# GpSimd takes the rotary sums and the keys' rest, the early loads change queues, and every engine's order is written anew

## The chip, the cores and the metric

The kernel runs on the 8 cores of one Trainium2 chip. Each core has a matrix engine (TensorE), a vector engine (VectorE), an engine for activation functions and copies (ScalarE), a general engine (GpSimd) and one that mostly issues transfers (SyncE); ScalarE issues transfers too. Every core takes 2 of the 16 sequences and works alone. The metric is the time on the device, in microseconds, of the slowest core.

## The reference

A block of cross attention and a feed-forward part with a mixture of experts, each behind a layer norm without weights; 16 sequences of 256 tokens, 256 features.

```python
def attention(query, key_value, kv_mask, w_q, w_k, w_v, w_out):   # 16 heads of 16, 4 key and value heads
    Q, K, V = query @ w_q, key_value @ w_k, key_value @ w_v         # split into heads
    Q, K = rope(Q), rope(K)             # [x1 cos - x2 sin, x1 sin + x2 cos]
    scores = where(mask, Q @ K.T / 4, lowest)                       # per head
    return (softmax(scores) @ V) @ w_out

def feed_forward(x):
    xc = silu(conv3(x) @ pw_w.T + pw_b)                             # depthwise, causal, 3 taps
    x1 = x + xc
    rw = softmax of the two largest of (x1 @ router_w.T + router_b), zero elsewhere   # 8 experts
    moe = sum_e rw[e] * silu(x1 @ expert_w[e].T + expert_b[e])
    h = rmsnorm(x1 + moe @ out_w.T + out_b) * norm_w
    return h + (gelu(h @ down_w.T + down_b) @ up_w.T + up_b)

x = x + attention(layernorm(x), ctx, ...)
x = x + feed_forward(layernorm(x))
```

## The kernel before

A core holds its 2 sequences (`s`) as 4 tiles (`i`) of 128 tokens, two to a sequence, and keeps all weights and results on the chip. The work goes tile by tile through three stages that overlap. The **beginning**: layer norm statistics (`ln1_stats`), subtraction of the mean (`centre`), transposes of x (`x_turn`), projections (`kv`, `q_proj`), the rotary step for keys and queries (`rope_k_part`, `rope_q_part`), a split of the result into a rounded part and its rest (`k_first` and `k_rest`, `q_first` and `q_rest`), and transposes of both (`k_turn`, `q_turn`), which ScalarE and VectorE copy into `kz` and `q_pair` (`k_pack0`, `k_pack1`, `q_pack`). **Attention**: `scores` makes 8 products of queries and keys for a tile, VectorE takes the row maxima of each (`maxima`); they are negated, transposed (`max_turn`) and brought into spare rows of `q_pair` by a copy and a small transfer (`max_rows`); `scores_T` makes the scores again, transposed and with the maximum subtracted; ScalarE takes the exponential (`exp_chunk`); `values` multiplies by V. Then the **feed-forward part**, in which `experts` has 16 steps of seven products of 512 columns.

The expert weights are used in two parts as well: ScalarE casts a quarter of them to the rounded part (`experts_first`, 4 times, `w_hi`), GpSimd subtracts (`experts_rest`, 8 times, `w_lo`).

A rotary step is two products with tables, `rk1` and `rk2` or `rq1` and `rq2`, and a sum of the first with the second, its halves swapped. In the kernel before all three are VectorE's, and the sums end `rope_k_part` and `rope_q_part`.

The order on every engine is written out by hand: the table `AT` gives each step of each tile a beat, each engine goes through the beats from 0 up, and at each beat issues what stands there. Engines wait for each other by semaphores alone, so a beat is a place in an order, not a time; an instruction that waits holds up everything behind it on its engine. `keep_warm` are products without use between the others, `WARM` says how many at each place; 18 more stand at the start.

```python
def due(step, beat):
    return [i for i, at in enumerate(AT[step]) if at == beat]
```

At the start SyncE issues x and the context of both sequences and waits for three of ScalarE's transfers before it issues the late weights and the experts' weights. ScalarE issues the masks, the weights of keys and values, the keys' table, the query weights and the queries' table, in this order. GpSimd's `wk_permute` and ScalarE's `wq_permute` rearrange the weights once they are there.

Of the kernel before, what the change touches and what calls it, by code (L numbers as in the profile page):

```python
# [9 lines left out]
F32R = mybir.dt.float32r  # L10
# [18 lines left out]
HALF = DH // 2  # L29
# [22 lines left out]
WARM = (3, 3, 23, 8, 2, 4, 1)  # L52
# [6 lines left out]
for _name, _size in W_SIZES:  # L59
# [21 lines left out]
    "bias_row": (35, 36),  # L81
    "store": (236, 239, 243, 245),
    "root1": (14, 20),
    "wk_permute": (13,),
    "q_rest": (33, 41, 60, 70),
    "key_cast": (11,),
    "qry_column": (15,),
    "fills": (16,),
    "bias_terms": (35,),
    "late_rest": (62,),  # L90
    "experts_rest": (36, 39, 44, 46, 49, 52, 55, 57),
    "root2": (110, 125, 155, 188),
    "route_gap": (131, 147, 192, 211),
    "routing": (145, 160, 195, 212),
    "root3": (207, 209, 232, 235),
    "residual": (215, 217, 237, 238),
# [39 lines left out]
    "apply_norm": (113, 129, 157, 190),
    "conv": (120, 133, 170, 194),
    "silu_residual": (127, 141, 179, 204),
    "u_rest": (138, 144, 182, 208),
    "top_two": (131, 146, 192, 211),  # L140
    "mix": (148, 158, 160, 164, 168, 173, 177, 183, 199, 201, 206, 209, 215, 217, 221, 224),
    "mix_rest": (198, 198, 227, 230),
    "scale_h": (212, 213, 234, 237),
    "result": (235, 238, 239, 243),
    "scale_norm_w": (43,),
    "keep_warm": (11, 17, 20, 29, 36, 55, 67),
    "key_turn": (13,),
    "x_turn": (16, 28, 38, 40),
    "kv": (14, 41),
    "q_proj": (18, 31, 45, 59),  # L150
    "k_turn": (26, 27, 50, 56),
    "q_turn": (33, 35, 46, 47, 63, 67, 79, 82),
# [4 lines left out]
    "scores_T": (
        72, 73, 76, 77, 79, 84, 84, 88, 89, 93, 94, 96, 97, 103, 104, 105, 109, 109, 113, 113, 116, 116,
        125, 126, 128, 131, 131, 135, 139, 140, 146, 146),
    "values": (80, 91, 98, 110, 118, 132, 152, 154),  # L160
    "o_turn": (95, 113, 139, 170),
    "on_turn": (102, 117, 144, 177),
    "att_out": (106, 120, 150, 181),
    "x2_turn": (115, 130, 166, 191),
    "pointwise": (122, 136, 175, 200),
    "router": (129, 145, 190, 208),
    "experts": (141, 147, 156, 160, 163, 167, 171, 178, 183, 187, 192, 197, 209, 212, 217, 220),
    "mix_turn": (195, 196, 223, 226),
    "mix_out": (202, 205, 228, 231),
    "h_turn": (215, 216, 236, 238),  # L170
    "down": (224, 225, 238, 239),
    "up": (233, 235, 241, 242),
# [15 lines left out]
def build(nc, a, out):  # L188
# [11 lines left out]
    with ctx:  # L200
# [204 lines left out]
        def _(sp):  # L405
            sp.dma_start(x[:, 0], a["x_tok"][0]).then_inc(S["x_in0"], 16)
            sp.dma_start(ctx_T[:, 0], a["ctx_T"][0]).then_inc(S["ctx_in0"], 16)
            sp.dma_start(x[:, 1], a["x_tok"][1]).then_inc(S["x_in1"], 16)
# [3 lines left out]
            sp.wait_ge(S["w_q_in"], 16)  # L412
# [26 lines left out]
        def _(pool):  # L439
# [312 lines left out]
        def _(dve):  # L752
# [47 lines left out]
            def rope_k_part(s):  # L800
# [13 lines left out]
                dve.wait_ge(S["rope_k_step"], 2 * s + 2)  # L814
                for t_ in range(NT):
                    at = slice(t_ * NG * DH, (t_ + 1) * NG * DH)
                    v.tensor_tensor(kf[s][:, t_, 0:NG * DH].rearrange("p (x a d) -> p x a d", a=2, d=HALF),  # L817
                                    rk1[:, at].rearrange("p (x a d) -> p x a d", a=2, d=HALF),
                                    rk2[:, at].rearrange("p (x a d) -> p x a d", a=2, d=HALF)[:, :, ::-1],
                                    ALU.add).then_inc(S["k_sum"], 1)  # L820
                dve.wait_ge(S["k_sum"], NT * (s + 1))
                v.tensor_copy(kf[s][:, :, NG * DH:], kf[s][:, :, 0:DH]).then_inc(S["k_ready"], 1)

            def k_rest(s):
                dve.wait_ge(S["kt_filled"], 1)
                dve.wait_ge(S["k_ready"], s + 1)
                dve.wait_ge(S["k_hi_ready"], s + 1)
                v.tensor_tensor(k_blocks(s)[:, :, 2].bitcast(F32R), eights(flat(kf[s])), k_blocks(s)[:, :, 0],
                                ALU.subtract).then_inc(S["k_lo_ready"], 1)
# [142 lines left out]
            for beat in range(BEATS):  # L972
# [405 lines left out]
```

## Time and profile before

| what | us |
|---|---|
| median of 3 runs (lowest, highest) | 131.33 (130.32, 131.75) |
| the profiled execution | 130.19 |
| span of its slowest core (core 3); of its fastest (core 0) | 128.4; 122.1 |
| TensorE busy in that span | 108.7 |
| VectorE busy | 84.1 |
| ScalarE busy | 67.0 |
| GpSimd busy | 40.6 |

The span is the time from the first to the last instruction of a core; the execution's own time is the slowest span and what lies around it. PE is TensorE, DVE VectorE, ACT ScalarE, POOL GpSimd, SP SyncE; L576 is line 576 of the kernel. A small q behind an engine is its sequencer, which issues transfers.

### The profile page before, as it was taken

The page shows a single profiled execution, that of the slowest core. Times are in us where ns is not written, and L with a number is a line of the kernel's source. Part 1 is how long each engine was busy: PE and PEld are TensorE (multiplying, and loading weights), DVE is VectorE, ACT ScalarE, POOL GpSimd, SP SyncE. Part 2 cuts the span into 40 slices and gives each one's busy share as a digit, 9 for nine tenths or more (in the row PEclk, how much of TensorE's full clock was granted, in tenths as well). Part 3 has the DMA queues.
Part 4 walks back from the last instruction along what each step waited for, and adds up shares of the span by engine and source line. Part 5 has one row for each costly group of instructions (what it writes and reads, how often), then busy time and mean ns, then how long its engine had stood idle before and what let it go on. Part 6 is the DMA issues. An engine that isn't in the chain of part 4 may idle for free.

```text
span 128.4 us, 1955 instructions; the slowest of 8 cores (122.1 to 128.4 us)
## 1 busy us (share of the span) xinstructions
PE 108.7 (85%) x626; PEld 82.3 (64%) x626; DVE 84.1 (66%) x203; ACT 67.0 (52%) x139; POOL 40.6 (32%) x84
## 2 busy tenths in 40 slices
PE   6609997059469799898999899999999999998981
PEld 4408785049337466364677588568888889786850
DVE  5835974026997995969796655446976579485322
ACT  0134141178083376774694899963453554258340
POOL 7918102087919220000110305061001333740350
PEclk9975799855995999999999999999999999999998
DMA  3570998300000000000000000000000000000022
GB/s 63 141 272 14 289 275 342 89 7 0 0 0 0 1 4 0 8 5 5 0 0 5 5 0 3 0 0 3 0 0 0 5 0 0 3 0 0 5 82 82
DMA packets 3258, 5.48 MB, mean 43 GB/s; under 512 B 1264, under 2 KB 2352, under 8 KB 3120
## 3 DMA queue, kind: packets, MB, share of 16 engines
q1 hardware_dynamic: 2240, 4.77, 12.1%
q10 hardware_dynamic: 1008, 0.59, 1.7%
q8 instruction: 5, 0.08, 0.3%
q14 instruction: 5, 0.04, 0.1%
HBM read 4.74 MB, written 0.52 MB: 41 GB/s over the span
## 4 chain that ended last, share of the span: by engine, by line
PE 60%; DMA 17%; DVE 9%; ACT 5%; issue 4%; ACTq 2%; POOL 1%; SPq 0%; DVEq 0%
DMA raw<-in_w_experts 11%; PE bank L1027 7%; PE bank L1028 7%; PE bank L1029 7%; PE bank L1154 6%; PE bank L1133 6%; DMA raw<-in_w_q 6%; PE bank L1167 5%; PE bank L1033 4%; PE bank L1038 3%; PE bank L1204 3%; PE bank L1188 3%; DVE mx L858 2%; DVE kf L817 2%; PE bank L1177 1%
## 5 line engine op out<-in xcount | busy, mean ns | idle before, releaser
L858 DVE TENSOR_REDUCE mx<-bank 128x2 f32<-128x512 f32 x32 | 21.2, 687 | 9.2 <-PE bank L1133 9.1
L1133 PE MATMUL bank<-kz,q_pair 128*128 128x512 f32 x32 | 15.7, 511 | 8.9 <-ACT q_pair L576 5.0
L648 ACT ACTIVATE probs<-bank 128x512 f32<-128x512 f32 x32 | 18.0, 600 | 3.8 <-PE bank L1154 2.9
L686 ACT ACTIVATE raw<-bank 128x512 f32<-128x512 f32 x16 | 9.6, 598 | 12.3 <-PE bank L1033 11.1
L1027 PE MATMUL bank<-w_hi,q_tok 128*128 128x512 f32 (+1 forms) x40 | 16.0, 399 | 0.0
L945 DVE SCALAR_TENSOR_TENSOR raw<-raw,rw 128x256 f32<-128x256 f32 x28 | 13.9, 496 | 3.1 <-ACT raw L686 2.2
L1028 PE MATMUL bank<-w_lo,q_tok 128*128 128x512 f32 (+1 forms) x40 | 14.9, 372 | 0.0
L1029 PE MATMUL bank<-w_hi,q_tok 128*128 128x512 f32 (+1 forms) x40 | 14.9, 372 | 0.0
L1133 PEld LDWEIGHTS bank<-kz,q_pair 128*128 128x128 f32 x32 | 6.5, 211 | 12.7 <-DVE mx L858 6.5
L447 POOL TENSOR_SCALAR rstd<-mv 128x1 f32<-128x1 f32 (+1 forms) x6 | 1.4, 229 | 38.8 <-DVE mv L889 38.7
L1154 PE MATMUL bank<-q_pair,kz 128*128 128x256 f32 x64 | 12.5, 302 | 1.1 <-ACT probs L648 1.1
L1154 PEld LDWEIGHTS bank<-q_pair,kz 128*128 128x128 f32 x64 | 9.7, 189 | 4.1 <-ACT probs L648 2.8
L504 POOL TENSOR_TENSOR w_lo<-raw,w_hi 128x512 fp32r<-128x512 f32 x8 | 10.2, 1297 | 3.6 <-ACT w_hi L576 3.6
L1114 PE MATMUL bank<-warm 128*128 128x256 bf16 x62 | 10.4, 326 | 1.1 <-POOL warm L451 1.1
L1033 PE MATMUL bank<-bias_rows,ones_b 128*128 128x512 f32 (+3 forms) x28 | 10.5, 375 | 0.0
L1114 PEld LDWEIGHTS bank<-warm 128*128 128x128 bf16 x62 | 7.1, 117 | 3.4 <-POOL warm L451 1.1
L1027 PEld LDWEIGHTS bank<-w_hi,q_tok 128*128 128x128 f32 x40 | 7.5, 188 | 2.0 <-issue 1.0
L1029 PEld LDWEIGHTS bank<-w_hi,q_tok 128*128 128x128 f32 x40 | 7.5, 188 | 1.5
L1167 PE MATMUL bank<-probs,v_aug 128*32 128x512 f32 x64 | 8.3, 603 | 0.0
L1028 PEld LDWEIGHTS bank<-w_lo,q_tok 128*128 128x128 f32 x40 | 7.6, 189 | 1.0
L576 ACT ACTIVATE w_hi<-raw 128x1024 fp32r<-128x1024 f32 (+1 forms) x5 | 4.6, 966 | 5.6 <-DMA raw<-in_w_experts 5.6
L1049 PE MATMUL bank<-w_kv,ctx_T 128*128 128x128 f32 x16 | 4.0, 429 | 3.2 <-POOL w_kv L462 3.2
(130 smaller groups left out, 212.4 us busy)
## 6 DMA issues: line engine op xcount, KB each, us to landing
raw<-in_w_experts SPq DMA_DIRECT2D x1, 2048.0 KB, 14.2
raw<-in_w_late SPq DMA_DIRECT2D x1, 840.0 KB, 6.5
x<-in_x_tok SPq DMA_DIRECT2D x2, 256.0 KB, 5.9
ctx_T<-in_ctx_T SPq DMA_DIRECT2D x2, 256.0 KB, 7.0
out_y<-probs SPq DMA_DIRECT2D x4, 128.0 KB, 1.7
raw<-in_w_q ACTq DMA_DIRECT2D x1, 256.0 KB, 8.0
w_kv<-in_w_kv ACTq DMA_DIRECT2D x1, 128.0 KB, 7.5
norm_w<-in_norm_w SPq DMA_DIRECT2D x1, 128.0 KB, 11.7
```

Source lines behind the costliest of these rows:

```text
L504: g.tensor_tensor(wx_part(w_lo, c, WX_RESTS), wx_part(raw, c, WX_RESTS), wx_part(w_hi, c, WX_RESTS).bitcast(F32), ALU.subtract).then_inc(S ...
L648: s_.activation(probs[:, kt, grp], ST_BANK[m % 2], ACT.Exp).then_inc(S["exp_ready"], 1)
L858: v.tensor_reduce(mx[:, i].rearrange("p (a y) -> p a y", a=2)[:, :, c], S_BANK[n % 2].rearrange("p (a n) -> p a n", a=2), axis=AX.X, op=AL ...
L945: v.scalar_tensor_tensor(acc[i], ys[n % 4][:, k], weight, acc[i], ALU.mult, ALU.add).then_inc(S["comb_step"], 1)
L1027: t.matmul(dst, l_hi, r_hi, start=start, stop=False)
L1028: t.matmul(dst, l_hi, r_lo, start=False, stop=False)
L1029: return t.matmul(dst, l_lo, r_hi, start=False, stop=stop)
L1033: return t.matmul(dst, ones_b[0:rows, :], bias_rows[0:rows, at:at + n], start=False, stop=True)
L1114: t.matmul(WARM_AT, warm[:, 0:P], warm, start=True, stop=True)
L1133: t.matmul(S_BANK[n % 2], q_pair[:, s, c, q * P:(q + 1) * P], keys_of(s, c % NG), start=True, stop=True).then_inc(S["s_mm"], 1)
L1154: last = t.matmul(ST_BANK[m % 2][:, half * T:(half + 1) * T], kz[:, s, K_SLOTS[grp][half], kt * P:(kt + 1) * P], q_pair[:, s, grp::NG, q * ...
L1167: last = t.matmul(PV_BANK[32 * grp:32 * grp + 32], v_aug[:, s, kt, grp], probs[:, kt, grp], start=(kt == 0), stop=(kt == NT - 1))
```

## The change

`AT` is written anew throughout, and so is `WARM`. Four edits stand beside it. The sums of the rotary step and the copy that ends the keys' (`q_sum`, `k_sums`) go to GpSimd, and so does the keys' rest (`k_rest`). The subtraction of the mean stays on VectorE. On ScalarE's queue the weights of keys and values come first. The query weights go from ScalarE's queue to SyncE's, as its third transfer, and SyncE waits for the two rotary tables in place of the query weights. What is computed doesn't change.

```diff
-WARM = (3, 3, 23, 8, 2, 4, 1)
+WARM = (5, 3, 3, 4, 6, 3)
...
-    "experts_first": (34, 42, 44, 51),
+    "experts_first": (43, 45, 47, 53),
...
             sp.dma_start(x[:, 0], a["x_tok"][0]).then_inc(S["x_in0"], 16)
             sp.dma_start(ctx_T[:, 0], a["ctx_T"][0]).then_inc(S["ctx_in0"], 16)
+            sp.dma_start(raw[:, 0:EARLY], a["w_q"]).then_inc(S["w_q_in"], 16)
             sp.dma_start(x[:, 1], a["x_tok"][1]).then_inc(S["x_in1"], 16)
             sp.dma_start(ctx_T[:, 1], a["ctx_T"][1]).then_inc(S["ctx_in1"], 16)
             sp.wait_ge(S["key_in"], 16)
             sp.wait_ge(S["tok_in"], 16)
-            sp.wait_ge(S["w_q_in"], 16)
+            sp.wait_ge(S["rope_k_in"], 16)
+            sp.wait_ge(S["rope_q_in"], 16)
             sp.dma_start(raw[:, EARLY:LATE], a["w_late"]).then_inc(S["w_late_in"], 16)
             sp.dma_start(raw[:, EXPERTS_AT:], a["w_experts"]).then_inc(S["wx_in"], 16)
...
+            def q_sum(i):
+                pool.wait_ge(S["rope_q_step"], 2 * i + 2)
+                g.tensor_tensor(qf[i].rearrange("p (x a d) -> p x a d", a=2, d=HALF),
+                                rq1.rearrange("p (x a d) -> p x a d", a=2, d=HALF),
+                                rq2.rearrange("p (x a d) -> p x a d", a=2, d=HALF)[:, :, ::-1],
+                                ALU.add).then_inc(S["q_ready"], 1)
+
+            def k_sums(s):
+                pool.wait_ge(S["rope_k_step"], 2 * s + 2)
+                for t_ in range(NT):
...
+                                    ALU.add).then_inc(S["k_sum"], 1)
+                pool.wait_ge(S["k_sum"], NT * (s + 1))
+                g.tensor_copy(kf[s][:, :, NG * DH:], kf[s][:, :, 0:DH]).then_inc(S["k_ready"], 1)
+
+            def k_rest(s):
+                pool.wait_ge(S["kt_filled"], 1)
+                pool.wait_ge(S["k_ready"], s + 1)
+                pool.wait_ge(S["k_hi_ready"], s + 1)
+                g.tensor_tensor(k_blocks(s)[:, :, 2].bitcast(F32R), eights(flat(kf[s])), k_blocks(s)[:, :, 0],
+                                ALU.subtract).then_inc(S["k_lo_ready"], 1)
...
+            act.dma_start(w_kv[:, 0:2].rearrange("p a k n -> p (a k n)"), a["w_kv"]).then_inc(S["w_kv_in"], 16)
             act.dma_start(key_m8.rearrange("p b t -> p (b t)"),
                           a["key_mask"].rearrange("b t -> (b t)").partition_broadcast(P)).then_inc(S["key_in"], 16)
             act.dma_start(tok_m8, a["qmask_tok"]).then_inc(S["tok_in"], 16)
-            act.dma_start(w_kv[:, 0:2].rearrange("p a k n -> p (a k n)"), a["w_kv"]).then_inc(S["w_kv_in"], 16)
             act.dma_start(rope_k, a["rope_k"]).then_inc(S["rope_k_in"], 16)
-            act.dma_start(raw[:, 0:EARLY], a["w_q"]).then_inc(S["w_q_in"], 16)
             act.dma_start(rope_q, a["rope_q"]).then_inc(S["rope_q_in"], 16)
```

From VectorE's `rope_k_part` and `rope_q_part` the same sums are taken out, and its `k_rest` goes. The table's effect shows in the order of instructions, at three places.

ScalarE, from the cast of the first keys (`k_tok`) on; `w_hi` is the cast of expert weights, `q_tok` that of queries, `kz` and `q_pair` the copies of transposed keys and queries, `max_T` that of the row maxima. Before:

```order
L576 ACTIVATE k_tok<-kf 128x20x16
L576 ACTIVATE kz<-bank 64x4x128 x2
L576 ACTIVATE xT<-bank 128x256
L576 ACTIVATE q_tok<-qf 128x64x8
L576 ACTIVATE w_hi<-raw 128x1024
L576 ACTIVATE q_pair<-bank 128x4x128 x2
L576 ACTIVATE q_tok<-qf 128x64x8
L576 ACTIVATE xT<-bank 128x256 x2
L576 ACTIVATE w_hi<-raw 128x1024 x2
```

And now:

```order
L611 ACTIVATE q_tok<-qf 128x64x8
L611 ACTIVATE kz<-bank 64x4x128
L611 ACTIVATE ident_r<-ident 128x128
L611 ACTIVATE kz<-bank 64x4x128
L611 ACTIVATE q_pair<-bank 128x4x128 x2
L611 ACTIVATE q_tok<-qf 128x64x8
L611 ACTIVATE xT<-bank 128x256
L611 ACTIVATE q_pair<-bank 128x4x128
L611 ACTIVATE xT<-bank 128x256
L611 ACTIVATE w_hi<-raw 128x1024 x3
L611 ACTIVATE max_T<-bank 32x128
L674 DMA q_pair<-max_T 4x8x128
```

The first cast of expert weights went from ahead of the first two `q_pair` to behind the third, and three of them stand directly ahead of `max_rows`; the first query cast went ahead of the key copies.

TensorE, ahead of the first transposed scores (`q_pair,kz`); `kz,q_pair` are scores, `ident,k_tok` and `ident,q_tok` the transposes of keys and queries, `w_qp,xT` a query projection. Before:

```order
L1085 MATMUL bank<-ident,k_tok 128x128 x4
L1133 MATMUL bank<-kz,q_pair 128x512 x3
L1114 MATMUL bank<-warm 128x256 x4
L1085 MATMUL bank<-ident,k_tok 128x128 x4
L1070 MATMUL bank<-w_qp,xT 128x256 x2
L1108 MATMUL bank<-ident,q_tok 128x128 x4
L1133 MATMUL bank<-kz,q_pair 128x512
L1141 MATMUL bank<-ident,neg_max 32x128
L1114 MATMUL bank<-warm 128x256
L1108 MATMUL bank<-ident,q_tok 128x128 x4
L1133 MATMUL bank<-kz,q_pair 128x512 x2
L1154 MATMUL bank<-q_pair,kz 128x256 x4
```

And now:

```order
L1152 MATMUL bank<-ident,neg_max 32x128
L1081 MATMUL bank<-w_qp,xT 128x256 x2
L1125 MATMUL bank<-warm 128x256 x10
L1144 MATMUL bank<-kz,q_pair 128x512
L1096 MATMUL bank<-ident,k_tok 128x128 x4
L1125 MATMUL bank<-warm 128x256 x3
L1165 MATMUL bank<-q_pair,kz 128x256 x4
L1144 MATMUL bank<-kz,q_pair 128x512 x2
L1096 MATMUL bank<-ident,k_tok 128x128 x4
L1081 MATMUL bank<-w_qp,xT 128x256 x2
L1165 MATMUL bank<-q_pair,kz 128x256 x2
```

The last key transposes and the last query projection went from ahead of the first transposed scores to behind them, and so did two groups of query transposes (four stand ahead of them now, six before).

GpSimd, from the first root of the variances (`rstd`) on; the sums write `kf` and `qf`, the rests `k_tok` and `q_tok`, the expert weights' rest `w_lo`. Before:

```order
L448 TENSOR_TENSOR rstd<-rstd,minus_half 128x2
L483 CAST q_tok<-tok_m 128x64
L487 MEMSET ones_b 128x128
L488 IOTA iota 128x8
L490 MEMSET z 128x1032
L447 TENSOR_SCALAR rstd<-mv 128x2
L448 TENSOR_TENSOR rstd<-rstd,minus_half 128x2
L469 TENSOR_TENSOR q_tok<-qf,q_tok 128x32x8
```

And now:

```order
L452 TENSOR_TENSOR rstd<-rstd,minus_half 128x2
L555 TENSOR_TENSOR kf<-rk 128x64 x2
L560 COPY kf<-kf 128x2x16
L487 CAST q_tok<-tok_m 128x64
L566 TENSOR_TENSOR k_tok<-kf,k_tok 128x20x8
L546 TENSOR_TENSOR qf<-rq 128x256
L473 TENSOR_TENSOR q_tok<-qf,q_tok 128x32x8
L546 TENSOR_TENSOR qf<-rq 128x256
L473 TENSOR_TENSOR q_tok<-qf,q_tok 128x32x8
```

Between the root and the first rest of queries stand the key sums, the keys' rest and the query sum, where fills of constants stood; the fills went to a later place.

## Rows read from the trace of the kernel before

**Rows 1.** Busy time and granted clock by stage, core 3; x is the number of instructions.

```profile
core 3 of [0, 1, 2, 3, 4, 5, 6, 7], span 128.4 us
...
0.00:26.90 26.90, 16.27 (x97) 12.52 (x97) 14.32 (x39) 7.08 (x13) 10.57 (x25) 0.84 0.59 177
26.90:46.30 19.40, 15.55 (x66) 11.58 (x66) 16.21 (x30) 10.04 (x18) 13.11 (x12) 0.79 0.01 2
46.30:76.90 30.60, 28.92 (x191) 19.70 (x191) 22.86 (x55) 22.44 (x48) 1.99 (x6) 1.00 0.01 3
76.90:116.00 39.10, 39.10 (x220) 31.65 (x218) 26.26 (x71) 22.02 (x48) 11.97 (x36) 1.00 0.00 1
116.00:128.40 12.40, 8.84 (x57) 6.84 (x56) 4.48 (x11) 5.38 (x14) 2.98 (x6) 0.96 0.13 44
```

**Rows 2.** The chain that ended last, core 3: start, duration, what.

```profile
11.03 14.23 DMA raw<-in_w_experts
```

**Rows 3.** ScalarE's timeline, core 3: start, duration, instruction, idle time before.

```profile
25.28 1.06 ACT L576 ACTIVATE w_hi<-raw 128x1024 fp32r<-128x1024 f32 x1 [5.55 <-DMA raw<-in_w_experts]
26.24 1.07 ACT L576 ACTIVATE q_pair<-bank 128x512 fp32r<-128x512 f32 x2
...
35.53 0.47 ACT L576 ACTIVATE k_tok<-kf 128x320 fp32r<-128x320 f32 x1 [3.69 <-DVE kf L822]
...
43.34 0.25 ACT L576 ACTIVATE max_T<-bank 32x128 fp32r<-32x128 f32 x1
43.63 0.96 ACTq L640 DMA_DIRECT2D q_pair<-max_T  x1
...
46.32 1.09 ACT L648 ACTIVATE probs<-bank 128x512 f32<-128x512 f32 x2 [0.51 <-PE bank L1154]
```

**Rows 4.** The same timeline of core 0.

```profile
core 0 of [0, 1, 2, 3, 4, 5, 6, 7], span 122.1 us
...
19.93 1.06 ACT L576 ACTIVATE w_hi<-raw 128x1024 fp32r<-128x1024 f32 x1 [1.25 <-DMA raw<-in_w_experts]
...
40.04 1.09 ACT L648 ACTIVATE probs<-bank 128x512 f32<-128x512 f32 x2 [0.38 <-PE bank L1154]
```

**Rows 5.** Timeline of core 3, 9 to 22 us.

```profile
9.00 0.43 DVE L758 BATCH_NORM_STATS2 st<-x 128x6 f32<-128x256 f32 x1 [1.52 <-DMA x<-in_x_tok]
9.22 0.40 POOL L462 COPY w_kv<-w_kv 128x128 f32<-128x128 f32 x1 [3.04 <-DMA w_kv<-in_w_kv]
...
10.59 1.16 ACT L595 ACTIVATE w_qp<-raw 128x256 f32<-128x256 f32 x2 [3.00 <-DMA raw<-in_w_q]
...
20.68 1.09 PE L1108 MATMUL bank<-ident,q_tok 128*128 128x128 f32 x8 [0.28 <-POOL q_tok L469]
```

**Rows 6.** Sums and rests, core 3.

```profile
12.53 0.35 DVE L817 TENSOR_TENSOR kf<-rk 128x64 f32<-128x64 f32 x2
...
16.48 0.42 DVE L850 TENSOR_TENSOR qf<-rq 128x256 f32<-128x256 f32 x1
...
19.90 0.73 POOL L469 TENSOR_TENSOR q_tok<-qf,q_tok 128x256 fp32r<-128x256 f32 x1 [6.44 <-ACT q_tok L576]
...
30.45 4.95 POOL L504 TENSOR_TENSOR w_lo<-raw,w_hi 128x512 fp32r<-128x512 f32 x4 [0.78 <-ACT w_hi L576]
...
31.84 2.42 DVE L817 TENSOR_TENSOR kf<-rk 128x64 f32<-128x64 f32 x2
```

**Rows 7.** TensorE's timeline, core 3: key transposes (two groups), a query projection.

```profile
17.18 1.04 PE L1085 MATMUL bank<-ident,k_tok 128*128 128x128 f32 x8
...
31.78 1.03 PE L1070 MATMUL bank<-w_qp,xT 128*128 128x256 f32 x4
```

**Rows 8.** The page: granted clock in 40 slices of 3.21 us; the costliest groups.

```profile
PEclk9975799855995999999999999999999999999998
...
L858 DVE TENSOR_REDUCE mx<-bank 128x2 f32<-128x512 f32 x32 | 21.2, 687 | 9.2 <-PE bank L1133 9.1
L1133 PE MATMUL bank<-kz,q_pair 128*128 128x512 f32 x32 | 15.7, 511 | 8.9 <-ACT q_pair L576 5.0
```

More of the change, by code:

```diff
@@ L80 @@
 AT = {
[L81 to L96, printed above, removed]
@@ L136 @@
[L136 to L147, printed above, removed]
@@ L148 @@
[L148 to L152, printed above, removed]
+    "bias_row": (92, 93),
+    "store": (220, 222, 226, 228),
+    "q_sum": (26, 31, 54, 63),
+    "k_sums": (20, 49),
+    "k_rest": (24, 52),
+    "root1": (15, 38),
+    "wk_permute": (11,),
+    "q_rest": (29, 36, 59, 69),
+    "key_cast": (13,),
+    "qry_column": (22,),
+    "fills": (93,),
+    "bias_terms": (91,),
+    "late_rest": (96,),
@@ new lines @@
+    "experts_rest": (55, 61, 65, 71, 74, 76, 79, 99),
+    "root2": (89, 111, 137, 161),
+    "route_gap": (120, 142, 176, 189),
+    "routing": (139, 162, 184, 196),
+    "root3": (180, 194, 216, 218),
+    "residual": (188, 219, 221, 222),
+    "ident_first": (31,),
+    "wq_permute": (16, 17),
+    "x_first": (15, 24, 38, 41),
+    "k_first": (23, 51),
+    "q_first": (28, 35, 58, 68),
+    "k_pack0": (29, 31, 55, 60),
+    "q_pack": (33, 34, 40, 52, 65, 73, 76, 77),
+    "max_rows": (49, 72, 88, 111),
@@ new lines @@
+    "exp_chunk": (
+        57, 59, 62, 63, 64, 67, 69, 71, 78, 80, 81, 82, 85, 86, 90, 91, 97, 98, 102, 104, 105, 106, 108,
+        113, 117, 120, 121, 124, 126, 132, 134, 136),
+    "o_copy": (75, 95, 122, 138),
+    "on_first": (84, 103, 131, 155),
+    "z_taps": (99, 114, 150, 169),
+    "gate_tanh": (110, 125, 161, 182),
+    "u_first": (119, 137, 164, 185),
+    "route_tanh": (127, 148, 184, 194),
+    "expert_silu": (145, 146, 147, 149, 162, 163, 172, 173, 174, 182, 186, 188, 194, 199, 201, 204),
@@ new lines @@
+    "mix_first": (168, 187, 209, 211),
+    "square": (179, 193, 215, 217),
+    "h_first": (198, 208, 220, 222),
+    "gelu": (214, 216, 223, 224),
+    "late_first": (92,),
+    "experts_first": (43, 45, 47, 53),
+    "ln1_stats": (11, 14, 21, 26),
+    "centre": (13, 18, 28, 34),
+    "masks": (15,),
+    "ln1_scales": (18, 51),
+    "key_column": (22,),
+    "rope_k_part": (19, 47),
+    "k_pack1": (31, 32, 56, 59),
+    "rope_q_part": (24, 29, 51, 61),
+    "maxima": (
+        35, 36, 38, 39, 41, 42, 44, 45, 49, 54, 55, 58, 63, 64, 66, 67, 70, 72, 73, 77, 79, 81, 83, 84, 89,
+        91, 93, 94, 96, 98, 101, 106),
@@ new lines @@
+    "negate": (46, 69, 86, 107),
+    "normalise": (80, 100, 128, 148),
+    "add_stats": (87, 108, 134, 158),
+    "apply_norm": (92, 112, 140, 163),
+    "conv": (103, 116, 154, 171),
+    "silu_residual": (113, 126, 164, 183),
+    "u_rest": (120, 138, 168, 186),
+    "top_two": (119, 139, 175, 189),
+    "mix": (146, 150, 152, 161, 166, 169, 176, 179, 190, 192, 194, 197, 200, 202, 205, 207),
+    "mix_rest": (174, 188, 210, 212),
+    "scale_h": (182, 199, 218, 220),
+    "result": (219, 221, 222, 226),
@@ L153 @@
+    "scale_norm_w": (137,),
+    "keep_warm": (30, 33, 36, 51, 52, 55),
+    "key_turn": (19,),
+    "x_turn": (13, 23, 38, 38),
+    "kv": (15, 45),
+    "q_proj": (20, 26, 48, 59),
+    "k_turn": (24, 28, 54, 58),
+    "q_turn": (30, 32, 39, 42, 62, 64, 74, 75),
     "scores": (
-        37, 39, 40, 43, 44, 49, 51, 53, 53, 65, 70, 71, 74, 75, 78, 79, 85, 85, 87, 89, 90, 95, 95, 97, 98,
-        102, 104, 106, 108, 108, 112, 116),
-    "max_turn": (66, 83, 101, 120),
+        34, 35, 37, 38, 40, 41, 42, 44, 46, 47, 53, 57, 57, 61, 65, 67, 69, 72, 72, 76, 78, 81, 83, 84, 86,
+        88, 92, 92, 95, 97, 98, 102),
@@ L157 @@
+    "max_turn": (47, 71, 87, 110),
     "scores_T": (
[L158 to L172, printed above, removed]
+        55, 56, 60, 61, 63, 65, 66, 70, 77, 78, 80, 81, 83, 84, 88, 89, 96, 96, 99, 100, 103, 106, 107, 111,
+        116, 117, 119, 122, 122, 131, 134, 134),
+    "values": (67, 72, 89, 93, 111, 114, 127, 138),
+    "o_turn": (78, 98, 126, 147),
@@ L173 @@
+    "on_turn": (82, 101, 130, 152),
+    "att_out": (84, 104, 132, 156),
+    "x2_turn": (97, 113, 151, 167),
+    "pointwise": (107, 119, 158, 178),
+    "router": (118, 130, 168, 186),
+    "experts": (123, 135, 140, 144, 148, 152, 160, 164, 169, 172, 181, 187, 193, 196, 199, 203),
+    "mix_turn": (167, 184, 207, 209),
+    "mix_out": (176, 190, 211, 213),
+    "h_turn": (185, 206, 219, 221),
+    "down": (207, 208, 221, 223),
+    "up": (216, 218, 224, 225),
 }
@@ L813, in rope_k_part @@
                               ks[:, :, 0].rearrange("p t (g d) -> p t g d", g=NG)).then_inc(S["v_ready"], 1)
[L814 to L829, printed above, removed]
             def k_pack1(n):
```

53 lines of the change are left out of this document (10 added, 43 removed).

## The prediction

> **What bounds the kernel now.** I read the stages first. The span of 128.4 us has a thin beginning and a full end: TensorE is busy 16.27 of the first 26.9 us and 15.55 of the next 19.4 (to the first exponential at 46.3), then 28.92 of 30.6, all of 39.1, and 8.84 of the last 12.4 [rows 1]. So from 46.3 on TensorE sets the time, and nothing is gained there by relieving another engine. Before 46.3 something else sets it, and the chain of waits names the largest piece: 14.23 us from issue to landing of the experts' weights [rows 2], although no expert runs before 76.9.
>
> ScalarE's timeline says why [rows 3]. ScalarE waits 5.55 us for that transfer, at `w_hi`, the first of four casts of expert weights (`experts_first`). Behind it in program order stands `q_pair`, the copy that the first scores need. It starts at 26.24, while its input left TensorE at 20.68 + 1.09 = 21.77 [rows 5]. So about 4.4 us of attention's start are lost to a weight that is not needed yet.
>
> The cores prove the weight of it. Core 0 ends at 122.1, core 3 at 128.4 [rows 1, 4]. On core 0 the same cast starts at 19.93 and the first exponential at 40.04; on core 3 at 25.28 and 46.32 [rows 3, 4]. From cast to exponential: 20.11 and 21.04 us. From exponential to end: 122.1 - 40.04 = 82.1, and 128.4 - 46.32 = 82.1. The end follows the first exponential us for us, and that follows a landing. So the question is when the first exponential comes in the changed kernel, and what is left to do after it.
>
> **The change, part by part.** Numbers are of core 3, the slowest core of the profiled execution (130.19 us, 1.8 beyond its span).
>
> *The casts move.* Three casts now stand behind the copies for scores of the first query tile and ahead of `max_rows`, which brings that tile's row maxima into `q_pair`. The scores no longer wait for the landing; the first exponential still does. Total bytes ahead of the experts' weights are the same and SyncE's new waits end with the last small table on ScalarE's queue, so I leave the landing at 25.28 (the other end seen is core 0's 19.93).
> From it: three casts at a pitch of 26.24 - 25.28 = 0.96 [rows 3] end at 28.2. `max_rows` takes 0.25 and its DMA issue holds ScalarE 0.96: 29.4. The second sequence's keys follow: cast 0.47, then the rest on GpSimd (between the 0.17 of one of VectorE's half-sums and the 1.2 of an obstructed one [rows 6] I take 0.55, near the 0.46 that 160 of 256 columns of GpSimd's 0.73 make), transposes 0.52 [rows 7], the first transposed scores like a score 0.51 [rows 8], three warm-up matmuls together no more than that, and some 0.5 of gaps between engines. That gives 32.4. ScalarE's own list in the same time (0.47, half of 1.07, 0.96 and another half of 1.07) gives 32.0.
>
> *Is the beginning ready by then?* Key weights go first: GpSimd's copy waited 3.04 us for them until 9.22. Query weights move from fifth on ScalarE's queue to third on SyncE's, where the second half of x was, which VectorE met at 9.0; their use started at 10.59 [rows 5]: 1.6 us earlier. VectorE had the first rotated queries at 16.48 + 0.42 = 16.90, but GpSimd's rest waited for ScalarE's cast of them until 19.90 [rows 6], since that cast stood behind key copies; now it stands ahead of them. With a cast of some 0.5 to 0.7 the rest could have begun by 17.7, so up to 2.2 are saved. The sum on GpSimd costs more: GpSimd's subtraction of this size takes 0.73, VectorE's sum 0.42 [rows 6], so 0.3 is lost. The transposes that ended at 21.77 end near 18.3, and the first score comes near 19 instead of 26.96. Eight scores at the 0.69 of a maximum [rows 8] and a gap of about 0.2 each end near 26; negation, key and value projection and two more scores follow: `max_turn` between 27.4 and 28.9. ScalarE is free at 28.2. The two arrive together, and for the later one I add 0.2: first exponential at 32.6, **13.7 us earlier** than 46.3.
> On the sums themselves the Trainium skill (GPSIMD Engine Reference, section Engine selection) speaks against the move: two-input elementwise work belongs on VectorE, GpSimd being about twice as slow. The rows agree nearly (0.73 against 0.42, 1.7 times); by the page's factor the sum would cost 0.84, an estimate, and the end would move by the 0.1 only if this chain came last.
>
> *What VectorE gets back.* In the second sequence VectorE's two half-sums took 2.42 against 0.35 in the first, while GpSimd ran four subtractions in 4.95 us [rows 6], and ScalarE waited 3.69 for them [rows 3]. Now they run on GpSimd before its first expert subtraction. This lies inside the 13.7 and isn't counted again.
>
> *What is pushed behind the first exponential.* In the old order 12 scores, 6 query transposes, all 4 key transposes and all 4 query projections stood ahead of it; now 11, 4, 3 and 3. So 0.5 (score) [rows 8] + 2 x 0.55 [rows 5] + 0.52 + 1.03 [rows 7] = **3.1 us** of TensorE work is added to the 82.1 that follow. The 1.7 us in which TensorE idles in 46.3 to 76.9 [rows 1] could hide part of it, which I leave for the range.
>
> *The clock.* After its idle time at 22 to 27 us TensorE was granted 0.5 in slices 9 and 10 (25.7 to 32.1 us) and again in slice 13, the lower of its two levels (1.2 of 2.4 GHz), and 0.9 or more from the 14th on, where it is busy without a pause [rows 8]. In the changed kernel TensorE waits near 29 to 31, and the lower level may reach into the full stretch. At most about 2 us of it at half rate; I take **0.5**. Two fewer loads of activation tables on ScalarE, and the new order of the tail, I cost at nothing: TensorE covers them (39.1 of 39.1).
>
> **Sum:** -13.7 + 3.1 + 0.5 = -10.1. On the profiled execution 130.19 - 10.1 = 120.1; the median of the runs is 131.33, so **121.2**.
>
> **Rivals.**
> *GpSimd becomes the bound.* Its chain from key sums to the first query rest has seven steps (two half-sums, a copy, the query mask, key rest, query sum, query rest). If each met VectorE's accesses as the obstructed half-sums did, 1.2 instead of 0.2 to 0.7, about 0.7 more, 5 us are added: `max_turn` near 32.5 and the first exponential near 36.8. Gain 13.7 - 4.2 - 3.6 = 5.9: **125.4**. For it: the 2.42 [rows 6]. Against: the obstructing instructions were 1.2 us long, and the early ones on VectorE in these rows are 0.2 to 0.7.
> The Trainium skill (SBUF — State Buffer, section Who interferes with whom) has the rule behind it: a VectorE instruction with two SBUF inputs and a GpSimd instruction that reads SBUF exclude each other, and whichever starts first holds the ports to its end. The trace agrees (0.35 against 2.42); which of the two is held now, no run here shows yet.
>
> *Pushed work is hidden.* If GpSimd and ScalarE, relieved, close TensorE's remaining gaps, the 3.1 + 0.5 vanish or the landing comes a little earlier: 131.33 - 13.3 = **118.0**. For it: 1.7 + 3.6 us idle after 46.3 [rows 1]. Against: the 3.6 lie in the tail, a pure chain.
>
> *The clock stays low, slower than before.* Of the 44 warm-up matmuls placed by beat 20 go. If the lower level lasted into the attention stage, each us of its 28.92 busy us would cost one more; from 10.1 us on, a third of the stage, the gain is gone, and with half the stage the time is 131.33 - 10.1 + 14.5 = **135.7**. Against: after the longest idle time the clock was back within three slices while TensorE was far from full [rows 8].
>
> *The change doesn't do what it says:* if the casts' wait still held up the scores (no: they stand behind three of the copies), or the landing slipped by as much as the order gains, the result would be within 1%.
>
> **How the numbers follow.** Forecast 0.57, hidden work 0.20, GpSimd chain 0.16, low clock 0.04, no effect 0.03. 1% (1.3 us) is about what a measurement of this kernel can tell from no change. The first three are faster by more than that: 0.93; same 0.03 plus a little of the clock case: 0.04; slower 0.03. The range takes in the hidden work (118.0, and a bit for an earlier landing) and the GpSimd chain at 125.4: 117.0 to 126.0.
>
> **What would show it.** In the changed profile: first score near 19 on slow cores (wrong if after 23); ScalarE still waiting for the experts' weights, but behind the third query copy, until about 25; `max_rows` right behind three casts near 28.2; first exponential near 32.6; 85 to 86 us from there to the end; half-sums on GpSimd well under 1 us each. The forecast fails if `max_turn` comes after 30, if the rest grows beyond 88, or if the granted clock stays below 0.9 after 40 us.

## The result and the profile after

The changed kernel takes 121.03 us (118.68 to 123.97, 4 runs) where the kernel before took 130.82 beside it: a ratio of 0.912 [0.897, 0.927]. Timed again, with more runs, the ratio was 0.917 [0.911, 0.922]. The ratios compare only executions in the chip's fast state, which of the four are those of 119.98 and 118.68 us (119.3 on average); the other two, the profiled one among them, had a lower granted clock on part of the cores. The forecast was 121.2: it meets the median of all four and lies 1.9 above the average of those two.

In the profiled execution core 6 is the slowest (120.3 us); I read core 7 (116.7 us, landing as late as core 6's) for the order of events and come back to core 6 for the clock. The lines below answer to those of the kernel before. First the page: busy time, granted clock, maxima and scores, which answer to [rows 8].

```profile
PE 106.1 (88%) x606; PEld 80.5 (67%) x606; DVE 77.3 (64%) x191; ACT 63.9 (53%) x137; POOL 46.5 (39%) x96
...
PEclk9976959999769999999999999999999999999855
...
L871 DVE TENSOR_REDUCE mx<-bank 128x2 f32<-128x512 f32 x32 | 21.0, 686 | 3.8 <-PE bank L1144 3.8
...
L1144 PE MATMUL bank<-kz,q_pair 128*128 128x512 f32 x32 | 14.8, 480 | 0.3
```

VectorE waits 3.8 us for scores in all, where it waited 9.1. Stages of core 7, cut at its first score, at its first exponential, and then at the same distances as in [rows 1] (PE, PEld, DVE, ACT, POOL busy, then granted clock):

```profile
core 7 of [0, 1, 2, 3, 4, 5, 6, 7], span 116.7 us
...
20.70:32.30 11.60, 9.92 (x61) 7.42 (x61) 9.47 (x20) 7.68 (x14) 4.32 (x9) 1.00 0.34 98
32.30:62.90 30.60, 29.69 (x198) 20.24 (x197) 24.26 (x57) 24.07 (x52) 16.51 (x23) 1.00 0.02 3
62.90:102.00 39.10, 38.44 (x219) 31.14 (x219) 24.36 (x69) 19.36 (x47) 11.61 (x35) 1.00 0.01 1
102.00:116.70 14.70, 11.39 (x69) 8.55 (x67) 6.26 (x15) 6.36 (x16) 3.63 (x7) 0.95 0.11 37
```

From the first exponential on TensorE is nearly full, as before; the stretch ahead of it shrank. ScalarE's timeline of core 7 answers to [rows 3]:

```profile
25.59 2.95 ACT L611 ACTIVATE w_hi<-raw 128x1024 fp32r<-128x1024 f32 x3 [1.09 <-DMA raw<-in_w_experts]
...
28.45 0.25 ACT L611 ACTIVATE max_T<-bank 32x128 fp32r<-32x128 f32 x1
28.73 0.96 ACTq L674 DMA_DIRECT2D q_pair<-max_T  x1
...
29.79 0.47 ACT L611 ACTIVATE k_tok<-kf 128x320 fp32r<-128x320 f32 x1 [1.09 <-issue]
...
32.26 0.60 ACT L682 ACTIVATE probs<-bank 128x512 f32<-128x512 f32 x1
```

The wait for the experts' weights is 1.09 now (5.55 before), and the three casts stand directly ahead of `max_rows`. What the other engines did on core 7, against [rows 5 to 7]:

```profile
11.69 0.49 DVE L840 TENSOR_TENSOR rk<-bank,rope_k 128x128 f32<-128x128 f32 x2 [1.16 <-DMA rope_k<-in_rope_k]
...
14.68 0.72 POOL L546 TENSOR_TENSOR qf<-rq 128x256 f32<-128x256 f32 x1 [0.30 <-DVE rq L864]
...
18.98 1.39 PE L1119 MATMUL bank<-ident,q_tok 128*128 128x128 f32 x8
...
20.71 0.90 PE L1144 MATMUL bank<-kz,q_pair 128*128 128x512 f32 x2
...
21.22 5.23 DVE L871 TENSOR_REDUCE mx<-bank 128x2 f32<-128x512 f32 x8 [1.12 <-PE bank L1144]
...
27.01 0.27 PE L1152 MATMUL bank<-ident,neg_max 128*32 128x128 f32 x1
...
27.37 0.60 POOL L555 TENSOR_TENSOR kf<-rk 128x64 f32<-128x64 f32 x2 [3.90 <-DVE rk L840]
...
30.43 0.52 POOL L566 TENSOR_TENSOR k_tok<-kf,k_tok 128x160 fp32r<-128x160 f32 x1 [2.19 <-ACT k_tok L611]
...
31.00 0.65 PE L1096 MATMUL bank<-ident,k_tok 128*128 128x128 f32 x4 [1.44 <-POOL k_tok L566]
```

The first score starts 4.9 us before the landing; in the kernel before it started 1.7 us behind it. The eight maxima run without a gap (5.23), `max_turn` starts at 27.01, and `max_T` still waits behind the third cast and starts at 28.45. So the landing of the experts' weights bounds the late cores still, only further down the program. The two late cores side by side, in us:

| | before, core 3 | after, core 7 |
|---|---|---|
| experts' weights land | 25.3 | 25.6 |
| first score | 27.0 | 20.7 |
| `max_turn` | 43.0 | 27.0 |
| first exponential | 46.3 | 32.3 |
| end | 128.4 | 116.7 |
| from exponential to end | 82.1 | 84.4 |

6.3 us are gained ahead of the first score, 9.7 between it and `max_turn` (16.0 to 6.3), 2.0 are given back between `max_turn` and the exponential, where the casts now stand (3.3 to 5.3), and 2.3 behind it.

### The profile page after: what moved, and what is told of

Same layout as the page of the kernel before. It is cut to its first block and busy times, and to the rows that moved or that the text cites. A ratio compares the mean times of both kernels' runs of the same rounds, so it can differ in the third digit from the quotient of the medians.

```text
span 120.3 us, 1912 instructions; the slowest of 8 cores (112.4 to 120.3 us)
## 1 busy us (share of the span) xinstructions
PE 106.1 (88%) x606; PEld 80.5 (67%) x606; DVE 77.3 (64%) x191; ACT 63.9 (53%) x137; POOL 46.5 (39%) x96
## 5 line engine op out<-in xcount | busy, mean ns | idle before, releaser
L1038 PE MATMUL bank<-w_hi,q_tok 128*128 128x512 f32 (+1 forms) x40 | 15.5, 388 | 0.7 <-DVE q_tok L912 0.7
L1144 PE MATMUL bank<-kz,q_pair 128*128 128x512 f32 x32 | 14.8, 480 | 0.3
L1040 PE MATMUL bank<-w_hi,q_tok 128*128 128x512 f32 (+1 forms) x40 | 14.9, 372 | 0.0
L1165 PE MATMUL bank<-q_pair,kz 128*128 128x256 f32 x64 | 13.2, 312 | 0.0
L720 ACT ACTIVATE raw<-bank 128x512 f32<-128x512 f32 x16 | 9.1, 600 | 5.9 <-PE bank L1044 5.9
L1165 PEld LDWEIGHTS bank<-q_pair,kz 128*128 128x128 f32 x64 | 10.5, 198 | 1.6 <-DMA q_pair<-max_T 0.8
L1044 PE MATMUL bank<-bias_rows,ones_b 128*128 128x512 f32 (+3 forms) x28 | 11.1, 398 | 0.0
L451 POOL TENSOR_SCALAR rstd<-mv 128x1 f32<-128x1 f32 (+1 forms) x6 | 1.5, 258 | 24.4 <-DVE mv L902 24.3
L508 POOL TENSOR_TENSOR w_lo<-raw,w_hi 128x512 fp32r<-128x512 f32 x8 | 10.1, 1279 | 0.0
L1125 PE MATMUL bank<-warm 128*128 128x256 bf16 x42 | 7.7, 343 | 1.1 <-POOL warm L455 1.1
L1096 PE MATMUL bank<-ident,k_tok 128*128 128x128 f32 x16 | 3.7, 377 | 5.1 <-POOL k_tok L566 5.1
L1125 PEld LDWEIGHTS bank<-warm 128*128 128x128 bf16 x42 | 5.1, 125 | 2.8 <-POOL warm L455 1.1
L1096 PEld LDWEIGHTS bank<-ident,k_tok 128*128 128x128 f32 x16 | 2.7, 188 | 6.3 <-POOL k_tok L566 5.7
```

The costliest lines, as they stand in the source:

```text
L508: g.tensor_tensor(wx_part(w_lo, c, WX_RESTS), wx_part(raw, c, WX_RESTS), wx_part(w_hi, c, WX_RESTS).bitcast(F32), ALU.subtract).then_inc(S ...
L720: s_.activation(flat(ys[n % 4]), EX_BANK[n % 4], ACT.Silu).then_inc(S["ys_ready"], 1)
L1038: t.matmul(dst, l_hi, r_hi, start=start, stop=False)
L1040: return t.matmul(dst, l_lo, r_hi, start=False, stop=stop)
L1044: return t.matmul(dst, ones_b[0:rows, :], bias_rows[0:rows, at:at + n], start=False, stop=True)
L1125: t.matmul(WARM_AT, warm[:, 0:P], warm, start=True, stop=True)
```

## The experiments

Each was timed beside the kernel before; a ratio is to that, with its 95% interval. `b_` names start from the kernel before, `a_` names from the changed one.

### Which part of the change moves the time

**Queues alone** (`b_queues`).

```diff
+            sp.dma_start(raw[:, 0:EARLY], a["w_q"]).then_inc(S["w_q_in"], 16)
...
-            sp.wait_ge(S["w_q_in"], 16)
+            sp.wait_ge(S["rope_k_in"], 16)
+            sp.wait_ge(S["rope_q_in"], 16)
```

with the transfer of `w_kv` first on ScalarE's queue and that of `w_q` gone from it.

> The kernel before with the edits of the transfer queues alone (key and value weights first, query weights third on SyncE's queue, SyncE waits for the rotary tables). Theory: the beginning still ends at ScalarE's cast of expert weights, which waits for their landing (25.3 us on the slowest core), so earlier small weights buy nothing: 0 to -0.8 us against before. Rival, that the earlier weights make the gain: about -1.6 us or more, the 1.6 us by which the query weights come earlier, handed through to the end.

Measured: 0.983 [0.975, 0.991], some 2.2 us. That is more than the theory's 0.8 and no less than the rival's 1.6, while the medians of all executions lie only 0.74 apart (130.51 and 131.25): the size stays open. ScalarE's timeline of core 4:

```profile
8.16 1.16 ACT L596 ACTIVATE w_qp<-raw 128x256 f32<-128x256 f32 x2 [3.45 <-DMA raw<-in_w_q]
...
24.91 1.06 ACT L578 ACTIVATE w_hi<-raw 128x1024 fp32r<-128x1024 f32 x1 [5.70 <-DMA raw<-in_w_experts]
```

The query weights are used 2 to 4 us earlier (7.2 to 8.2 over the cores, 9.4 to 11.1 before), and the time is spent waiting at the same cast: the first score is still 1.7 us behind the landing on every core. So an early beginning isn't handed through while this wait stands in front, and the rival's mechanism isn't there. Where the small gain comes from is not shown: landings are 20.1 to 24.9 us (19.9 to 25.3 before), and the slowest core of this profile ends at 128.7, no sooner than that of the kernel before.

**The casts alone** (`b_casts`).

```diff
-    "experts_first": (34, 42, 44, 51),
+    "experts_first": (42, 42, 44, 51),
```

> The kernel before with one number changed: the first cast of expert weights goes from beat 34 to 42, behind the first two copies of transposed queries and the transposes of x. Theory: the first score starts near 22.5 instead of 27 us on the slowest core, and the first exponential and the end follow by 4 to 5 us: about 126.5. Rival, that the casts' place doesn't matter because VectorE's maxima and the rotary sums set the first exponential: less than 1.5 us.

Measured: 0.965 [0.956, 0.974]. ScalarE's timeline of core 1:

```profile
21.98 1.09 ACT L576 ACTIVATE q_pair<-bank 128x512 fp32r<-128x512 f32 x2 [1.65 <-PE bank L1108]
...
25.47 3.47 ACT L576 ACTIVATE w_hi<-raw 128x1024 fp32r<-128x1024 f32 x4 [1.18 <-DMA raw<-in_w_experts]
...
43.39 1.08 ACT L648 ACTIVATE probs<-bank 128x512 f32<-128x512 f32 x2 [0.81 <-PE bank L1154]
```

`q_pair` no longer waits for the weights; first scores come at 21.1 to 22.9, first exponentials at 40.1 to 43.4 (40.0 to 46.3 before). One number in the table takes 3.5% off, and the cores come closer together.

**The sums and the keys' rest alone** (`b_sums`): `q_sum`, `k_sums` and `k_rest` on GpSimd, as in the change, at the places that they had.

> The kernel before with the rotary sums and the keys' rest on GpSimd, everything else in the order of before. Theory: the wait for the expert weights stays, so the first sequence gains nothing; in the second sequence VectorE's two half-sums and copy no longer take 3.5 us beside GpSimd, but now stand in line with GpSimd's subtractions: 0 to -2 us. Rival, that relieving VectorE is the main gain: -4 us or more.

Measured: 0.990 [0.984, 0.995]. Timeline of core 2, ScalarE, GpSimd, TensorE:

```profile
32.11 0.47 ACT L609 ACTIVATE k_tok<-kf 128x320 fp32r<-128x320 f32 x1 [0.93 <-POOL kf L558]
...
38.17 2.49 POOL L506 TENSOR_TENSOR w_lo<-raw,w_hi 128x512 fp32r<-128x512 f32 x2
...
40.61 0.73 POOL L471 TENSOR_TENSOR q_tok<-qf,q_tok 128x256 fp32r<-128x256 f32 x1
...
41.40 0.66 PE L1118 MATMUL bank<-ident,q_tok 128*128 128x128 f32 x4 [2.02 <-POOL q_tok L471]
```

The obstructed half-sums are cured: ScalarE waits 0.93 for the second keys where it waited 3.69. But from landing to first exponential it is 20.8 us, against 21.0 [rows 3]. The gain turned into a new wait: the next rest of queries stands on GpSimd behind 2.49 us of expert subtractions, and TensorE waits 2.02 for it. So in the old order GpSimd does hold up TensorE, by what is queued on it; its own sums are not stretched (0.32 for each half-sum on this core).

**The order with the casts put back** (`a_casts_back`).

```diff
-    "experts_first": (43, 45, 47, 53),
+    "experts_first": (32, 45, 47, 53),
```

> The changed kernel with one number changed back: the first cast of expert weights stands ahead of the first copy of transposed queries again (beat 32). Theory: the first score waits for the landing again and comes near 27 us on the slowest core, the first exponential some 10 us later, near 37, and the end 4 to 5.5 us later than in the changed kernel: about 125.5. Rival, that GpSimd's sums and the rest of the order make the gain: 121 to 122.

Measured: 0.949 [0.939, 0.959]. ScalarE's timeline of core 2:

```profile
24.82 1.06 ACT L611 ACTIVATE w_hi<-raw 128x1024 fp32r<-128x1024 f32 x1 [7.73 <-DMA raw<-in_w_experts]
...
38.30 0.60 ACT L682 ACTIVATE probs<-bank 128x512 f32<-128x512 f32 x1
```

The first score is again 1.7 us behind the landing, and 3 to 4% of the gain are gone, as much as `b_casts` gave. The rest of the new order keeps 5%: from first score to first exponential it is 11.8 us on this core, 19.3 in the kernel before (27.0 to 46.3), less the 2.3 that it pushes behind. What makes these 5% is not taken apart: the rest of the table, `WARM` and the queues stay together here, and no run puts the queues or `WARM` of the changed kernel back alone. The sums, next, have no measurable part in them.

**The sums put back to VectorE** (`a_sums_back`, and the same kernel again beside the changed one, `a_sums_back2`).

```diff
-                g.tensor_tensor(qf[i].rearrange("p (x a d) -> p x a d", a=2, d=HALF),
+                v.tensor_tensor(qf[i].rearrange("p (x a d) -> p x a d", a=2, d=HALF),
...
-                g.tensor_copy(kf[s][:, :, NG * DH:], kf[s][:, :, 0:DH]).then_inc(S["k_ready"], 1)
+                v.tensor_copy(kf[s][:, :, NG * DH:], kf[s][:, :, 0:DH]).then_inc(S["k_ready"], 1)
```

> The changed kernel with the rotary sums and the keys' rest on VectorE again, at the beats they have now. Theory: they are short and off the chain that sets the first exponential, except the second keys' rest, which is as short on VectorE: within 1 us of the changed kernel, 120 to 122. Rival, that VectorE was the bound of the beginning: 124 or more.

> The changed kernel with the sums and the keys' rest on VectorE, again, now beside the changed kernel itself. In its first profile the stretch behind the first exponential was 86.1 us against 84.4. Theory now: the sums cost VectorE time in the attention stage, so it is 1 to 2 us slower than the changed kernel at like landings. Rival: the gain in the beginning cancels that, within 0.7 us.

> The changed kernel itself, beside the next three on one chip. 119.5 to 121.5, with the first exponential 7 to 7.5 us after the landing on the cores where that is late, and 84 to 85 us from there to the end.

Measured: 0.912 [0.904, 0.921] and 0.910 [0.904, 0.916], and `after_again`, the changed kernel beside the second, 0.917 [0.911, 0.922]. The intervals overlap: my theory that the sums' move is worth 1 to 2 us missed, and the rival (it cancels) held. The profile shows what cancels. `a_sums_back2`, core 1, behind the first exponential:

```profile
32.58 2.53 POOL L508 TENSOR_TENSOR w_lo<-raw,w_hi 128x512 fp32r<-128x512 f32 x2
...
33.94 1.45 DVE L839 TENSOR_TENSOR qf<-rq 128x256 f32<-128x256 f32 x1
...
36.05 0.50 PE L1144 MATMUL bank<-kz,q_pair 128*128 128x512 f32 x1 [1.39 <-DVE mx L865]
...
36.82 0.60 ACT L651 ACTIVATE probs<-bank 128x512 f32<-128x512 f32 x1 [1.47 <-PE bank L1165]
```

VectorE's sum, 0.42 undisturbed [rows 6], took 1.45 while GpSimd's subtraction ran; the maxima behind it came late, TensorE waited 1.39 and ScalarE 1.47. From first exponential to end it is 86.0 to 86.3 on every core here, 84.3 to 84.5 in the changed kernel where the clock is full. So cores whose weights land early gain by the move (landing 20.7: end 111.9, against 114.9 and 115.4 here). Cores that land near 24 gain little or nothing: they end at 115.2 to 117.8 in `after_again` and at 116.8 here (landing 24.1); all but the first of them ran for a while at the lower clock (below). The slowest core sets the metric.

The Trainium skill has the rule for this row (SBUF — State Buffer, section Who interferes with whom): whichever of the two engines starts first keeps the shared ports for its whole instruction. The trace agrees: the second of the two subtractions started 0.11 before the sum and ended at 35.11, and the sum ended 0.28 behind it, 1.45 long against 0.42.

### What holds the changed kernel now

**The casts behind the first exponential's chain** (`a_casts_later`).

```diff
-    "experts_first": (43, 45, 47, 53),
+    "experts_first": (53, 53, 62, 68),
```

> The changed kernel with the casts of expert weights at beats 53, 53, 62, 68: behind max_rows, the second keys' cast and the third query copy, two of them among the exponentials. Theory: max_rows starts with max_turn, near 27 us on the latest cores, no longer behind three casts; the first exponential comes at 29 to 31 instead of 32 to 33, and the end 1.5 to 2.5 us earlier: about 119. Rival, that ScalarE, full with 32 exponentials, gives the gain back later: 120.5 to 121.5.

**The experts' weights issued ahead of the late weights** (`a_swap`; `b_swap` is the same edit in the kernel before).

```diff
-            sp.dma_start(raw[:, EARLY:LATE], a["w_late"]).then_inc(S["w_late_in"], 16)
             sp.dma_start(raw[:, EXPERTS_AT:], a["w_experts"]).then_inc(S["wx_in"], 16)
+            sp.dma_start(raw[:, EARLY:LATE], a["w_late"]).then_inc(S["w_late_in"], 16)
```

> The changed kernel with the experts' weights issued ahead of the late weights. Theory: they land about 3 us earlier, and as the first exponential still follows the landing by three casts, the end comes up to 3 us earlier, until max_turn is the later one: about 118.5. Rival, that the changed kernel no longer hangs on the landing: within 1 us of it.

> The kernel before with the experts' weights issued ahead of the 840 KB of late weights. Theory: they land 3 to 4 us earlier, the casts follow, and the end follows us for us: -3 to -4 us, about 127.5. Rival, that the landing is not what sets the first exponential: within 1 us of before.

Measured: `a_casts_later` 117.69 us (116.34 to 119.39), with 130.75 for the kernel before; `a_swap` 116.0 us (115.43 to 116.86), 0.888 [0.879, 0.897]; `b_swap` 126.34, 0.962 [0.953, 0.970]. All three gain, `a_casts_later` and `b_swap` more than expected (117.7 against 119, and 5 us against 3 to 4): the landing held the late cores, in the changed kernel too. In `a_casts_later` no cast waits for it (casts start at 25.6 to 28.7, landings are 19.8 to 24.3). In `a_swap` the weights land at 16.7 to 21.4. ScalarE's timeline of its core 6:

```profile
20.94 2.95 ACT L611 ACTIVATE w_hi<-raw 128x1024 fp32r<-128x1024 f32 x3 [0.37 <-DMA raw<-in_w_experts]
23.80 0.25 ACT L611 ACTIVATE max_T<-bank 32x128 fp32r<-32x128 f32 x1
...
27.76 0.60 ACT L682 ACTIVATE probs<-bank 128x512 f32<-128x512 f32 x1
```

The casts end within a microsecond of `max_turn` (23.1 on this core), the wait is 0.37, and the cores end within 2.3 us of each other (111.5 to 113.8; 112.4 to 120.3 in the changed kernel). Swapping two lines is worth 2 to 3% to the changed kernel, and its time is the lowest measured, though its interval overlaps those of the next two.

**Both together, and both with the sums on VectorE** (`a_best`, `a_best_sums`).

> The changed kernel with both edits that helped: experts' weights issued ahead of the late ones, and their casts at beats 53, 53, 62, 68. Theory: each takes the landing off the path, so they don't add: the first exponential stays at about 28, where max_turn sets it, as in either alone, and the time at 115.5 to 116.5. Rival, that the gains add: 114 or less.

> The kernel with both edits, and the sums and the keys' rest on VectorE. With the landing off the path only the sums differ: theory 1 to 2 us slower than with the sums on GpSimd, by 86.1 against 84.4 us behind the first exponential. Rival: no difference of more than 0.7 us.

Measured: 0.904 [0.895, 0.913] and 0.896 [0.888, 0.904]. The two edits don't add up, as expected, since each removes the same wait; `a_best`, with a median of 118.1 us and first exponentials at 28.1 to 29.9, even stays behind its forecast of 115.5 to 116.5. Part of it is that `a_casts_later`'s place has a price of its own: two casts (2.00 us) stand between `max_rows` and the first exponential, so that from `max_turn` to it takes 4.9 to 5.0 us, against 4.1 to 4.7 in `a_swap`. The sums make no difference that can be measured here either, where my theory had expected one. The profile of `a_best_sums` says why: from first exponential to end it is 84.8 to 84.9 us on every core (84.7 to 84.8 in `a_best`), not the 86.1 of `a_sums_back2`. With the casts later, the last query sum on VectorE takes 0.9 to 1.0 instead of 1.4 to 1.5. That fits the collision with GpSimd's subtractions as the price of the sums on VectorE, and not the sums as such.

### The clock

Two cores of `after_again` whose weights landed at the same time, 24.1. Columns as above; the number behind the five busy times is the granted clock. Core 2, which ends at 115.2:

```profile
24.00:28.00 4.00, 4.00 (x27) 3.38 (x27) 3.60 (x11) 3.11 (x4) 0.81 (x3) 1.00 0.02 5
28.00:32.00 4.00, 2.71 (x21) 2.23 (x20) 2.66 (x5) 3.51 (x7) 2.46 (x3) 1.00 0.01 4
32.00:36.00 4.00, 4.00 (x29) 3.33 (x32) 3.64 (x8) 3.72 (x9) 3.82 (x4) 1.00 0.00 0
```

Core 5, which ends at 117.8:

```profile
24.00:28.00 4.00, 1.99 (x15) 1.40 (x13) 2.65 (x6) 3.11 (x4) 0.59 (x3) 1.00 0.02 5
28.00:32.00 4.00, 2.47 (x12) 2.28 (x13) 0.69 (x1) 2.74 (x5) 2.44 (x3) 0.51 0.01 4
32.00:36.00 4.00, 4.00 (x18) 3.36 (x18) 1.84 (x4) 2.35 (x5) 1.95 (x2) 0.63 0.00 0
```

Core 5 had its first score at 17.1, 2.3 us before core 2; so it was done with its scores early and waited longer for the same casts. TensorE was busy 1.99 of the four us, was then granted 0.51 of its 2.4 GHz, which is the lower level of 1.2, and had the full clock back only in the course of the next four. Its first exponential came at 31.7 (30.9 on core 2) and its end 86.0 us later (84.3): 2.5 us in all.

The two cores lie on different dies of the chip (cores 0 to 3 and 4 to 7), but pairs on one die show the same. In `after_again` core 1, on core 2's die, had its first score at 16.9 and was busy 1.74 of the same four us; it was granted 0.72 in the next four and 0.85 in the four behind them, and ended at 116.2, 1.0 behind core 2, though its weights had landed 0.6 earlier. In `a_sums_back` core 4 was busy 2.25 of these four us and granted 0.57 in the next, core 6 of its die 2.82 and 1.00; core 4's weights landed 0.6 earlier, and its first exponential came 0.3 later.

Where the casts hardly wait for the landing or not at all, no core shows this: 84.3 to 84.8 us from exponential to end on 23 of the 24 cores of `a_swap`, `a_casts_later` and `a_best`, and on the last (core 1 of `a_swap`, 86.1) the lower clock lies in the tail, 0.66 from 104 us on. Core 6 of the first profile, 87.2 from exponential to end where core 7 has 84.4, has both: counted from the exponential, it is 1.0 behind core 7 after five us, with a granted clock of 0.63 from 32 to 36 us, stays so up to 110 us, and loses the other 1.8 in the tail (the last two digits of the page's PEclk row). That the idle time causes the lower clock is read from these pairs; no run changed the idle time alone.

## Why the prediction was right, and where not

*What bounds.* Right: the wait for the experts' weights stood in front of the first scores, and the first exponential sets the end. `b_casts`, `b_swap` and `a_casts_back` each show it alone.

*From landing to first exponential*, 7.3 us by the sum (25.28 to 32.6). Measured 6.7 on core 7 (25.59 to 32.26), with each piece near its size: casts 2.95, `max_rows` 0.25 and 0.96, keys' cast 0.47, rest 0.52 (0.55 predicted), transposes and three warm-up products (to 31.74), scores. The gaps were smaller than the 0.5 added for them. On core 6, with the same landing, the exponential came at 33.0.

*The beginning.* The first score was to come near 19, and came at 17.1 to 20.7. It is late on cores 6 and 7 (19.6 and 20.7), where VectorE waited 0.96 and 1.16 for the keys' table, until 11.42 and 11.69; the other cores had it by 10.4. On core 7 this explains only a part of the delay.

*`max_turn`* was the step that missed: predicted 27.4 to 28.9, together with ScalarE, and measured 23.4 to 27.0. I gave each score a gap of 0.2 behind its maximum, 7.1 for eight; they took 5.7 (20.71 to 26.45), and 0.6 more to `max_turn` instead of 1.4 to 2.9, since projections ran between the scores and not behind them. On late cores the casts cover this error. It also means that the casts were the sole bound there and not one of two that arrive together, which left the 2 to 3% that `a_swap` found and the forecast didn't see.

*Pushed work* was to add 3.1. Behind the first exponential TensorE's busy time grew by 2.66 (79.52 against 76.86, from the last three stages of either table) and its idle time fell by 0.36 (4.88 against 5.24): 2.3. The size was too large by 0.8; the rival in which all of it is hidden fell. (That rival's price is 0.4 off by its own terms: without the 3.1 and the 0.5 the sum gives 131.33 - 13.7 = 117.6, not 118.0.)

*The clock* was to cost 0.5, and the tail nothing. On core 7 it costs nothing behind the exponential (1.00 in both stages, 0.95 in the tail); on core 6 it costs 1.0 there and 1.8 in the tail. It is a matter of the core, and in both profiles the slowest core has it. So the time was met partly by luck, as errors offset: a core with core 7's landing would have been forecast to end at 118.6 (128.4 - 10.1 + 0.3) and ended at 116.7, and core 6, with the same landing, ended 3.6 behind that. By the two ratios the change gains 11.5 and 10.9 us, where the sum had 10.1.

*GpSimd as the bound* fell for the new order: sums of 0.3 each (0.60 for two), 0.72 for the queries', and on no core longer than 0.60 and 0.74, so none was obstructed. Half-sums far under 1 us were promised and came. `b_sums` shows another way in which GpSimd can hold the chain, a queue of its own subtractions and not longer steps.

The rule of the Trainium skill that the prediction weighed (GPSIMD Engine Reference, section Engine selection: two-input work about twice as slow on GpSimd) is borne out by the sum itself, 0.72 against 0.42, and decides nothing: with the sums on either engine the kernel's time is the same within the intervals.

## What to carry to other kernels

Look for a wait on an in-order engine whose data nobody needs yet, and see what is queued behind it; then ask first whether its transfer can be issued ahead of others: two swapped lines, worth 4% in the old order and 2 to 3% in the new. When cores get their data at different times, one profile is already an experiment: compare the same two events on an early and a late core. Before an operation goes to a less busy engine, look at what stands in front of it there (2.49 us of subtractions ate what the move had won), and judge it on the slowest core, not on the mean.

## What the hardware showed beyond that

The same 2 MB transfer, issued at the same place of the program, landed at 19.5 us on one core and 25.6 on another of one execution of the changed kernel, and the ends of these two were 112.5 and 116.7. Issued ahead of 840 KB of late weights it landed at 16.7 to 21.4 (`a_swap`), 3 to 4 us earlier on the last core (25.6 and 24.1 in the two profiles of the changed kernel), while the late weights came at 18.9 to 23.3 (13.4 to 17.9 before the swap) and nothing behind them grew longer: from exponential to end it is 84.3 to 84.5 us on seven of eight cores.

A core that is ready earlier can finish later: of two cores with the same landing the one whose first score came 2.3 us sooner ended 2.5 us behind the other. In between, its TensorE was granted 0.51 and 0.63 of the clock over eight us.
